# Attention with a feed-forward gate: TensorE's order in periods of three chunks

## What was changed

TensorE's order becomes a list of steps, three steps to a period of three chunks; each step is some score halves, a place for a side unit, some chunks to weigh, and another place. Scores run three halves ahead of the weighing, by halves and no longer by chunks; the ring keeps its size, as six halves. The first eleven periods but the first have three places for side units, the others two; no place lies ahead of the end of the third chunk, at a head's first chunk, or at its last. An output projection takes such a place of its own from a head's fifth chunk on. The waits of a side unit on its inputs now stand ahead of its wait for the emptied bank. The check is no longer a side unit: it comes behind the last chunk.

At the start, ten more steps of the layer norm of the later rows are ahead of VectorE's wait for the first query projection; the first head's values are saved ahead of the low part of its queries; GpSimd's rounding of the fc1 weights moves behind the squares of the later heads; ten warming transposes of TensorE ahead of the first scores are gone. Some SBUF tensors move, and PSUM is named by banks.

```diff
-WARM = (34, 6, 6, 10, 18)
+WARM = (34, 6, 6, 18)
 HIDDEN_STEPS = 6
-RING = 3
+REST_STEPS = 10
+RING = 6
+SCORE_SLOTS = 3
 CHUNKS = GROUPS * CH
+HALVES = 2 * CHUNKS
-CHECK = FC2 + EH * FC
-SIDE_SLOTS = [t for t in range(CHUNKS) if t < CH or t % CH >= 5][:CHECK + 1]
+SIDE = FC2 + EH * FC
+PROJECT_FROM = 4
+FIRST_SIDE = 2
+FULL_PERIODS = range(1, 11)
+
+def pe_order():
+
+    steps, half, t = [(range(0, SCORE_SLOTS), False, range(0), False)], SCORE_SLOTS, 0
+    for period in range(-(-CHUNKS // 3)):
+        full = period in FULL_PERIODS
+        for halves, before, chunks, behind in ((2, full, 1, True), (3, full, 2, False), (1, False, 0, not full)):
+            steps.append((range(half, min(half + halves, HALVES)), before, range(t, min(t + chunks, CHUNKS)), behind))
+            half, t = steps[-1][0].stop, steps[-1][2].stop
+    return steps
+
+def side_order():
+
+    places, unit, projected = {}, 0, 0
+    for i, (halves, before, chunks, behind) in enumerate(STEPS):
+        for behind_chunks, wanted, weighed in ((False, before, chunks.start), (True, behind, chunks.stop)):
+            g, c = divmod(weighed - 1, CH)
+            if not wanted or weighed <= FIRST_SIDE or weighed - 1 >= CHUNKS - 1 or (c < 1 and g) or c > CH - 2:
+                continue
+            if projected < g and c >= PROJECT_FROM:
+                places[i, behind_chunks] = ("project", projected), weighed - 1, halves.stop - 1
+                projected += 1
+            elif unit < SIDE:
+                places[i, behind_chunks] = unit, weighed - 1, halves.stop - 1
+                unit += 1
...
@@ gpsimd
             square(0)
-            round_weights(0)
...
             for g in range(1, GROUPS):
                 square(g)
+            round_weights(0)
@@ vector
-            for _ in range(2 * LATER):
+            for _ in range(2 * LATER + REST_STEPS):
                 next(rest)
             dve.wait_ge(q0_in_psum, 1)
...
+            save_values(0, q0_ps).then_inc(values_ready, 1)
             dve.wait_ge(q0_hi_ready, 1)
...
-            save_values(0, q0_ps).then_inc(values_ready, 1)
@@ tensor
-            turn_keys0(1)
             pe.wait_ge(own_diag_ready, 1)
-            pe.wait_ge(values_ready, 1)
             head_tops(0, 1, top0_ps).then_inc(tops_in_psum, 1)
-            keep_warm(PA, WARM[3])
+            turn_keys0(1)
...
             def attention(again):
-                scores(again, 0)
-                if not again:
-                    turn_keys0(2)
-                    turn_keys0(3)
-                for t in range(CHUNKS):
-                    if t + 1 < CHUNKS:
-                        scores(again, t + 1)
-                    if not again and t in SIDE_SLOTS:
-                        if t > CH and t % CH == 5:
-                            pe.wait_ge(s_saved, EH * (t // CH))
-                        side(again, SIDE_SLOTS.index(t))
-                    weigh(again, t)
-                    if t % CH == 3 and t >= CH:
-                        project(again, t // CH - 1)
-                keep_warm(PC, WARM[4])
+                for i, (halves, _, chunks, _) in enumerate(STEPS):
+                    for n in halves:
+                        score_half(again, n)
+                        if n == 1 and not again:
+                            turn_keys0(2)
+                            pe.wait_ge(keys0_ready, 2)
+                            turn_keys0(3)
+                    side_at(again, i, False)
+                    for t in chunks:
+                        weigh(again, t)
+                    side_at(again, i, True)
+                if not again:
+                    pe.wait_ge(side_free, SIDE)
+                    pe.wait_ge(s_saved, EH * (GROUPS - 1))
+                    pe.wait_ge(excess_ready, 6)
+                    pe.transpose(acc_ps[0][0:1, 0:P], excess_top[:, :], ident[:, :]).then_inc(check_in_psum, 1)
+                keep_warm(score_ps[2], WARM[3])
                 project(again, GROUPS - 1)
```

More of the change, by code:

```diff
@@ L36 @@
 LATER = GROUPS - 1
-WARM = (34, 6, 6, 10, 18)
+WARM = (34, 6, 6, 18)
 HIDDEN_STEPS = 6
-RING = 3
+REST_STEPS = 10
+RING = 6
+SCORE_SLOTS = 3
 CHUNKS = GROUPS * CH
+HALVES = 2 * CHUNKS
 NEWTON = 3
 TURN_X, PROJECT_Q, ROWS_Q, TURN_H, TOP, FC1, FC2 = 0, 2, 4, 6, 8, 9, 9 + EH * FC
-CHECK = FC2 + EH * FC
-SIDE_SLOTS = [t for t in range(CHUNKS) if t < CH or t % CH >= 5][:CHECK + 1]
+SIDE = FC2 + EH * FC
[10 more added lines that the diff above has]
+    return steps
+STEPS = pe_order()
+def side_order():
[11 more added lines that the diff above has]
+                unit += 1
+    assert unit == SIDE and projected == GROUPS - 1
+    return places
+SIDE_PLACES = side_order()
+SIDE_AT = {unit: weighed for unit, weighed, _ in SIDE_PLACES.values() if unit in range(SIDE)}
+SCORED_AT = {unit: half for unit, _, half in SIDE_PLACES.values()}
+ORDER_OF_SIDES = [unit for unit, _, _ in SIDE_PLACES.values()]
+SIDES_BEFORE_PROJECT = [ORDER_OF_SIDES.index(("project", g)) - g for g in range(GROUPS - 1)]
+HEAD_OF_SIDE = [(SIDE_AT[n] - 1) // CH for n in range(SIDE)]
+WEIGHED_BEFORE = {n: chunks.start for halves, _, chunks, _ in STEPS for n in halves}
+for n in range(RING, HALVES):
+    assert (n - RING) // 2 < WEIGHED_BEFORE[n]
 def build_program():
@@ L82, in build_program @@
             query_rows = early.enter_context(nc.sbuf_tensor("query_rows", [P, CH, 2, 2, HD], F32R))
-        ring = sb("ring", [P, RING, CH * P])
+            q0_hi = early.enter_context(nc.sbuf_tensor("q0_hi", [P, CH, HD], F32R))
+            q0_lo = early.enter_context(nc.sbuf_tensor("q0_lo", [P, CH, HD], F32R))
+        ring = sb("ring", [P, RING, 2 * QT])
         y_hi = sb("y_hi", [P, FC, ROWS], F32R)
@@ L160, in build_program @@
         s2_c = column(EH * FC)
-        PA, PB, PC, PD = [ctx.enter_context(nc.psum_tensor(f"pair{i}", [P, 2 * QT], F32)) for i in range(4)]
-        score_ps = [PA, PB, PC]
-        acc_ps = [PD[:, 0:QT], PD[:, QT:2 * QT]]
+        scores_ps = ctx.enter_context(nc.psum_tensor("scores", [P, SCORE_SLOTS * 2 * QT], F32))
+        accs_ps = ctx.enter_context(nc.psum_tensor("accs", [P, 2 * QT], F32))
+        score_ps = [scores_ps[:, i * 2 * QT:(i + 1) * 2 * QT] for i in range(SCORE_SLOTS)]
+        acc_ps = [accs_ps[:, 0:QT], accs_ps[:, QT:2 * QT]]
+        bank = [scores_ps[:, i * QT:(i + 1) * QT] for i in range(2 * SCORE_SLOTS)]
         x_loaded = [sem(f"x_loaded{g}") for g in range(GROUPS)]
@@ L273, in s_place @@
         def s_place(g, h):
[L275 to L285, removed]
+            return acc_ps[g % 2][:, h * P:(h + 1) * P] if g < GROUPS - 1 else bank[h][:, 0:P]
+        query_bank = [bank[4], acc_ps[0]]
+        key_bank = [bank[5], acc_ps[1], acc_ps[0], acc_ps[1]]
+        x0_ps, q0_ps, top0_ps = bank[0][:, 0:EH * P], bank[1][:, 0:EMB], bank[3][:, 0:P]
         @block.sync
@@ L471, in exp_u, with exponential @@
                 act.activation(gate_den[:, h, :], gate_den[:, h, :], ACT.Exp, scale=-1.0).then_inc(exp_u_ready, 1)
-            def exponentials(again, t):
-                g, c = divmod(t, CH)
-                if not again and c == 0:
+            def exponential(again, n):
+                g = n // (2 * CH)
+                if not again and n % (2 * CH) == 0:
                     act.wait_ge(shift_ready, min(g, 1) + 1)
[L478 to L482, removed]
-            for t in range(CHUNKS):
-                exponentials(0, t)
+                act.wait_ge(scored, again * HALVES + n + 1)
+                act.activation(ring[:, n % RING, :], score_ps[n % SCORE_SLOTS], ACT.Exp,
+                               bias=0.0 if again else shift[:, g:g + 1], scale=SCALE).then_inc(exped, 1)
+            for n in range(HALVES):
+                exponential(0, n)
                 for f in range(FC):
-                    if t == SIDE_SLOTS[FC1 + EH * f + 1] + 1:
+                    if n == SCORED_AT[FC1 + EH * f + 1]:
                         tanh(0, f)
                 for h in range(EH):
-                    if t == SIDE_SLOTS[FC2 + FC * (h + 1) - 1] + 2:
+                    if n == SCORED_AT[FC2 + FC * (h + 1) - 1] + 2:
                         exp_u(0, h)
@@ L498, in _ @@
                     exp_u(1, h)
-                for t in range(CHUNKS):
-                    exponentials(1, t)
+                for n in range(HALVES):
+                    exponential(1, n)
         @block.vector
@@ L753, in excesses @@
                 dve.tensor_reduce(excess_top[:, :], excess[:, :], AX.X, ALU.max).then_inc(excess_ready, 1)
[L755 to L799, removed]
-                    else:
[L801 to L821, removed]
-                        gate_reciprocal(0, 0, g)
-                    if t == SIDE_SLOTS[-1] + 3:
-                        gate_reciprocal(0, 1, g)
@@ L825, in _, with side @@
-            finish(0, GROUPS - 1)
+            def side(n):
+                if n < PROJECT_Q:
+                    h = n - TURN_X
+                    dve.wait_ge(side_in_psum, n + 1)
```

(189 more changed lines are left out.)

55 lines of the change are left out of this document (27 added, 28 removed).

## The program it belongs to

```python
def reference(x, wq, bq, wu, bu, ffn...):
    xn = _layernorm(x)                                   # (2, 2048, 256)
    q = einsum('bse,oe->bso', xn, wq) + bq               # keys and values are q too
    qh = q.reshape(16, b, s, 16)                         # a plain reshape
    attn = softmax(einsum('hbqd,hbkd->hbqk', qh, qh) / 16)
    s = einsum('bse,oe->bso', einsum('hbqk,hbkd->hbqd', attn, qh).reshape(b, s, 256), wu) + bu
    h = _layernorm(xn) * gamma + beta
    z = silu(h @ dequant(fc1) + b1) @ dequant(fc2) + b2  # 256 -> 1024 -> 256
    return x + s * silu(xn + 0.5 * z)
```

## Baseline

| | before |
|---|---|
| median of 3 runs | 183.4 us (183.08 to 183.58) |
| the profiled execution | 183.6 us, slowest core's span 182.0 us |
| spans of the eight cores | 180.1 to 182.0 us |
| PE busy | 159.2 us (87%) |
| ACT busy | 141.8 us (78%) |
| of this, the exponentials (L481) | 133.4 us, 128 of them |
| of this, the eight tanh of fc1 (L467) | 5.2 us |
| of this, the two exponentials of the gate (L471) | 1.3 us |
| ACT idle ahead of L481 | 19.4 us, 19.1 of it waiting for scores (L990) |
| DVE busy | 85.5 us (47%) |
| GpSimd (POOL) busy | 39.6 us (22%) |

### Its profile

How to read it: one execution, slowest core, us unless ns; L and a number is a source line. 1 busy time by engine, 2 the same in 40 slices (tenths; PEclk the granted TensorE clock), 3 DMA queues, 4 the chain that set the end, 5 groups by cost and what they waited for, 6 DMA issues and landing times.

```text
span 182.0 us, 3299 instructions; the slowest of 8 cores (180.1 to 182.0 us)
## 1 busy us (share of the span) xinstructions
PE 159.2 (87%) x1003; PEld 62.4 (34%) x1003; DVE 85.5 (47%) x201; ACT 141.8 (78%) x145; POOL 39.6 (22%) x52
## 2 busy tenths in 40 slices
PE   5967369998899998999999989999999799988770
PEld 5856113332233322433333324333333243222160
DVE  2647764587633470384444634533558033370060
ACT  3033805777879999899999998999999989999700
POOL 4033000352640440024333310000100000058300
PEclk9999956999999999999999999999999999999998
DMA  5895000049999999940000000000000000000201
GB/s 101 209 308 200 0 0 0 0 72 109 120 117 110 128 116 110 128 42 2 0 0 4 0 2 2 4 0 0 0 4 0 0 0 4 0 0 29 61 9 36
DMA packets 9592, 9.21 MB, mean 51 GB/s; under 512 B 1121, under 2 KB 8802, under 8 KB 9314
## 3 DMA queue, kind: packets, MB, share of 16 engines
q1 hardware_dynamic: 9570, 8.94, 34.5%
HBM read 3.70 MB, written 0.52 MB: 23 GB/s over the span
## 4 chain that ended last, share of the span: by engine, by line
PE 67%; issue 9%; ACT 9%; DVE 9%; POOL 1%; DVEq 0%; ACTq 0%; POOLq 0%
PE pair L1033 26%; PE pair L990 17%; ACT ring L481 9%; PE pair L979 6%; PE pair L878 6%; PE pair L970 5%; PE pair L1047 2%; PE pair L949 2%; DVE ln_tmp L538 2%; DVE own_diag L569 1%; DVE ln_rstd L543 1%; PE pair L944 1%; DVE length L560 1%; DVE values L554 1%; PE pair L893 1%
## 5 line engine op out<-in xcount | busy, mean ns | idle before, releaser
L481 ACT ACTIVATE ring<-pair,shift 128x1024 f32<-128x1024 f32 x128 | 133.4, 1128 | 19.4 <-PE pair L990 19.1
L1033 PE MATMUL pair<-ring,values 128*32 128x512 f32 x512 | 69.7, 616 | 5.9 <-ACT ring L481 5.9
L990 PE MATMUL pair<-queries,keys 64*128 64x512 f32 x256 | 47.6, 449 | 1.1 <-DVE keys L602 1.1
L990 PEld LDWEIGHTS pair<-queries,keys 64*128 64x128 f32 x256 | 19.9, 186 | 53.0 <-issue 52.7
L673 DVE SCALAR_TENSOR_TENSOR u<-pair,s_quarter,u 128x512 f32<-128x512 f32 x16 | 12.0, 752 | 20.2 <-PE pair L979 20.2
L1033 PEld LDWEIGHTS pair<-ring,values 128*32 128x32 f32 x512 | 10.6, 108 | 29.5 <-issue 29.4
L404 POOL TENSOR_SCALAR y_hi<-xn 128x512 fp32r<-128x512 f32 x8 | 4.9, 619 | 36.8 <-DVE xn L654 36.8
L878 PE MATMUL pair<-ident 128*128 128x128 f32 x74 | 11.3, 317 | 1.9 <-POOL ident L354 1.9
L411 POOL TENSOR_SCALAR q_sq<-q_sq 128x512 f32<-128x512 f32 x2 | 1.2, 617 | 53.7 <-ACT q_sq L471 53.7
L878 PEld LDWEIGHTS pair<-ident 128*128 128x128 f32 x74 | 10.4, 167 | 3.1 <-issue 3.0
L645 DVE SCALAR_TENSOR_TENSOR y_pre<-pair,cols,y_pre 128x512 f32<-128x512 f32 x8 | 6.0, 750 | 10.7 <-PE pair L970 10.7
(11 more groups left out here) (95 smaller groups left out, 120.3 us busy)
## 6 DMA issues: line engine op xcount, KB each, us to landing
w_int<-fc_q SPq DMA_DIRECT2D x2, 1024.0 KB, 10.4
keys<-q_hi SPq DMA_DIRECT2D x12, 128.0 KB, 6.6
keys<-q_lo SPq DMA_DIRECT2D x12, 128.0 KB, 7.8
queries<-q_hi SPq DMA_DIRECT2D x12, 64.0 KB, 6.4
queries<-q_lo SPq DMA_DIRECT2D x12, 64.0 KB, 7.9
x_in<-x_rows SPq DMA_DIRECT2D x4, 128.0 KB, 3.7
xT<-x_cols SPq DMA_DIRECT2D x1, 512.0 KB, 12.6
out_cols<-res SPq DMA_DIRECT2D x4, 128.0 KB, 1.9
```

Of the source, the lines that this page charges most:

```text
L481: act.activation(ring[:, t % RING, h * 2 * QT:(h + 1) * 2 * QT], score_ps[half % 3][:, :], ACT.Exp, bias=0.0 if again else shift[:, g:g + ...
L990: mm = pe.matmul(target[:, b * QT:(b + 1) * QT], keys[half, g, c, :], queries[half, g, 4 * h:4 * h + 4, :].rearrange("p c n -> p (c n)"), ...
L1033: mm = pe.matmul(acc_ps[g % 2][q * VW:(q + 1) * VW, :], values[:, g, c, :], ring[:, t % RING, q * QT:(q + 1) * QT], start=(c == 0), stop=( ...
```

## Expected

TensorE and ScalarE were taken to share the limit, with the larger loss early. Exponentials ending near 162 us, 9 to 10 us earlier, less 3 to 4 us of stalls, left some 6 us: 177.0 us, between 172.5 and 181.0.

## On the chip

Faster: a run takes 2.5% less time than it did.

The kernel after took 178.52 us (178.1 to 179.59, 4 runs) against 183.36 us for the kernel before in the same comparison; the ratio is 0.9746, 95% interval 0.9701 to 0.9791. It is faster by 4.8 us.

What follows compares the result with a forecast made beforehand.

Steps and rivals of the forecast that it cites:

- The 5.3 us idle: ScalarE's idle while TensorE stood 3.75 us at the first side unit for the layer norm; 5.33 us, to go almost whole.
- the further 4 us up to 40 us: ScalarE's other idle time between 20 and 40 us; about half of the 4 us should go.
- The two engines become nearly even: TensorE per period: 6.9 us with three units, 6.3 with two; ScalarE: 6.1 us of exponentials plus up to 1 of tanh.
- ten periods near 7 us and the rest near 6.3 us: Pace after the first eight exponentials: ten periods with three side units near 7 us each, those with two near 6.3.
- The sum itself: First exponential near 17.5 us, eight at ScalarE's pace, then the periods: exponentials end near 162 us, 9 to 10 us earlier.
- The reserve of 3 to 4 us for stalls: 3 to 4 us lost to VectorE's second-norm steps between side units and fc1's inputs behind GpSimd's moved rounding.
- A first exponential near 17.5 us: Start of ScalarE's exponentials, from which the forecast counted the eight exponentials and the periods.
- The tail stays: The time behind the last exponential was forecast to stay unchanged.
- The main mechanism: Early in the kernel, TensorE's 3.75 us wait at the first side unit goes, and ScalarE's 5.33 us idle almost whole.

## Review

### Why the prediction was right in size, and where it failed

The main cause of the 4.8 us is that TensorE no longer stands in front of its first side unit. In the kernel before, this unit stood ahead of the weighing of the first chunk, the normalised rows came 3.75 us later, and nothing behind the unit could start, though the first chunk's exponentials had ended at 19.82 us; its weighing began at 25.24 us, and ScalarE idled 5.33 us. Timeline of the kernel before, core 2, ScalarE's first exponentials and that weighing:

```profile
17.70 2.12 ACT L481 ACTIVATE ring<-pair,shift 128x1024 f32<-128x1024 f32 x2 [2.75 <-PE pair L990]
25.24 1.94 PE L1033 MATMUL pair<-ring,values 128*32 128x512 f32 x8
```

Behind the stall TensorE's granted clock on this core was 0.50 from 25 to 30 us, so that the next units, weighings and scores were slow as well: the weighing of that first chunk took 1.94 us, and 1.06 us in the old order with the first three chunks free. The cause is shown from three sides: the kernel before with nothing changed but that its first three chunks have no unit took 178.36 us against 183.67; the new order with the units early and the layer norm late, which brings the wait back (2.61 us), took 184.06 us against 183.27 for the kernel before; the same with the layer norm early took 179.7 us. Either remedy, later units or earlier rows, takes most of the loss away; the change has both, and later units alone would have done: the new order with the whole start of the kernel before, late rows included, took 178.12 us.

The Trainium skill states of matmuls the same that this stall shows: "MATMULs start and complete in program order" (PSUM — Partial Sum Buffer, section Engine vs sequencer instructions); the trace agrees, with the weighing that was ready at 19.82 us and began behind the unit at 25.24 us. On the clock the Trainium skill says that "the default state is throttled, and activity releases the throttle" (TensorE: Matmul & The Clock Gate, section What's actually happening); the trace agrees with a fall to half and a return, 0.50 from 25 to 30 us and 0.96 from 30 to 35 us, while TensorE was busy all the time.

Point by point:

- "The 5.3 us idle should go almost whole, and of the further 4 us up to 40 us about half": the first half was right, the second wasn't. The 5.33 us are gone, but of the other 3.9 us that ScalarE idled between 20 and 40 us in the kernel before, 3.7 us are still there, as the new gaps of 2.45 and 1.24 us. In this window ScalarE won 5.6 us (10.74 us busy before, 16.29 after) against about 7.3 forecast. Up to the end of the 8th exponential, ahead of those gaps, it won 7.5 us. The clock's part had been left out: the forecast spoke of waiting alone, while slow matmuls behind the stall were part of the loss. Between two cores of the kernel before with the same wait of 3.75 us, one at a clock of 0.50 from 25 to 30 us and one at 0.77, the first eight exponentials differ by 1.3 us.
- "The two engines become nearly even", with "ten periods near 7 us and the rest near 6.3 us": this step failed. On core 4, which kept the full clock there, the ten periods (the 8th to the 68th exponential) took 75.2 us, 7.5 each, and the rest 65.3 us, 6.5 each. The old order with its first three chunks free needed 71.2 us for the first sixty, though it leaves more units for later. From the 8th exponential to the last, the new order took 140.55 us and the old one, with three free chunks, 138.81. So up to the last exponential the new order cost 1.7 us (1.1 us with the old start put back, on the cores that kept the full clock). From there to the end the old order took longer, 11.2 us against 9.6 on core 4, for a cause that is not shown, and the two kernels took the same time, 178.36 us with the old order and 178.52 with the new: the periods gained nothing. Of the 3.5 us that the slowest core gave back, 1.7 us are the new order's; 0.6 us the old order gives back too when its first chunks are free (138.81 against 138.17 us); and 1.1 us went with the clock of that core, told below. The mechanism is read from the trace: the score slots are filled in bursts of three halves, which last ScalarE 3.1 us, and when two units, a weighing and waits for VectorE, or a unit and two weighings, come between two bursts, ScalarE runs dry (2.45, 1.24 and, behind a wait and a fallen clock, 3.40 us; on core 4, at full clock, 2.46, 1.24 and 1.78 us). No run with more slots or shorter bursts tests it.
- The sum itself: a first exponential at 17.5 us, eight at 1.02 us, ten periods of 7 us and ten of 6.3 us end at 158.7 us and not at the 162 that the prediction names; the 3.3 us between the two come from no term that it states. Measured on core 4, the twenty periods took about 7.5 us more than forecast, waits for VectorE included. The reserve of 3 to 4 us for stalls and those 3.3 us together nearly cover it. That the forecast time came so near is in this part luck.
- Stalls of 3 to 4 us, for which VectorE and the rounding on GpSimd were named: the size was about right. TensorE's waits for VectorE after 20 us sum to 4.3 us on core 6, the longest 1.1 us for the second norm. A wait of TensorE for GpSimd, whose moved rounding was expected to hold up fc1, isn't among its waits.
- "A first exponential near 17.5 us": right only for the cores that set the time. On five cores it starts at 15.9 to 16.1 us, on three near 17.8. Those three are the ones whose TensorE clock fell: from 14 to 18 us their granted clock was 0.59, 0.59 and 0.63, on the other five 1.00, after all eight had stood 1.9 to 2.7 us waiting for VectorE's key rows. With the whole start of the kernel before put back the kernel took 178.12 us, so the earlier start didn't matter for the slowest core.
- "The tail stays": right, 10.3 us after and 10.4 before.
- What was left out: the clock of single cores. On two cores of eight it fell again near 42 us, and they are the slowest of the profiled execution. From the 8th to the last exponential, core 6 took 141.66 us and core 4 took 140.55. Together with its later start (1.9 us) and a longer tail (0.7 us) this makes the 3.8 us between their spans. The six cores without the second fall span 174.1 to 175.6 us; with the 1.6 us between span and time of that execution, the kernel would have taken an estimated 177 us without it, about the forecast.

The measured 178.52 us lies in the range of 172.5 to 181.0 us. The main mechanism, the stall at the first side unit, was right and about rightly sized; the periods were credited with a pace that they didn't reach, and the reserve for stalls and a sum that came out too high made up for it.

### What to carry to other kernels

A unit of side work in an engine's fixed order costs its wait, and everything ready behind it waits too; put it behind the moment its inputs are there, or make the inputs earlier, and test either remedy alone in the old order before building a new one. A reordering should be judged by when the nth piece of the main work ends, since that separates a stall taken away at the start (7.5 us here) from a loss spread over the rest (3.5 us); the tail behind the last piece has to be compared as well. When units move, look at what hangs on the last of them: two chunks later was enough to make the last head's step wait 4.82 us for the store of an earlier head.

### What the runs showed of the hardware that was not expected

A short wait was followed by a lower clock on some cores and not on others. In the kernel after, all eight cores wait 1.1 us for the second norm near 40 us. On cores 6 and 7 the granted clock from 40 to 45 us was 0.66, and on core 6 two chunks were weighed in 3.14 us; on the other six it was 1.00, and on core 4 the same weighing took 1.92 us. Timeline and window of core 6, then of core 4:

```profile
40.81 1.04 PE L1024 MATMUL accs<-ident,hn 128*128 128x128 f32 x4 [1.13 <-DVEq L818]
41.79 3.14 PE L1095 MATMUL accs<-ring,values 128*32 128x512 f32 x16
40.00:45.00 5.00, 4.19 (x22) 1.42 (x24) 3.38 (x8) 2.05 (x3) 4.15 (x4) 0.66 1.16 118
```

```profile
38.89 0.63 PE L1024 MATMUL accs<-ident,hn 128*128 128x128 f32 x4 [1.14 <-DVEq L818]
39.45 1.92 PE L1095 MATMUL accs<-ring,values 128*32 128x512 f32 x16
40.00:45.00 5.00, 4.43 (x36) 1.52 (x28) 4.06 (x9) 3.22 (x4) 3.69 (x4) 1.00 1.20 119
```

What sets the two apart is not shown.

VectorE's scaling of the 128 x 128 identity for the first head's shift took 1.43 us in the kernel before, while GpSimd was rounding weights, 0.29 us in the kernel after, where GpSimd rounded no weights then, and 1.05 us with the old start put back. On all eight cores of both kernels with the rounding, VectorE's instruction began while GpSimd's was under way and ended 0.07 to 0.09 us behind it, so it looks as if it waited for its end. What the two share is not shown.
